# Second w1 piece loaded behind chunk 0's loads, and the first w1 unit's fields loaded by ScalarE in three transfers

### What does this kernel compute?

```python
# 39 embedding tables, rows of 32 floats, gathered by ids (512 x 39)
e = stack([tbl_f[ids[:, f]] for f in range(39)], axis=1)      # 512 x 39 x 32
hidden = x = e
for i in range(3):                                            # LAYER_SIZE 200, 200, 200
    z = einsum('bmd,bnd->bmnd', x, hidden).reshape(B, -1, D)  # all products field x hidden
    cur = relu(einsum('bcd,co->bod', z, W[i]) + b[i][None, :, None])
    hidden, direct = (cur[:, :100], cur[:, 100:]) if i < 2 else (cur, cur)
    finals.append(direct)
z = sum(concatenate(finals, axis=1), axis=-1)                 # 512 x 400
h = relu(concatenate([z, dense_ctx], axis=1) @ W_top1 + b_top1)
h = relu(h @ W_top2 + b_top2)
y = h @ W_top3
```

### What does the change do?

The load of the second w1 piece (600 KB) moves from ScalarE's queue at the start to SyncE's queue behind chunk 0's last pair load. Its split moves from ahead of chunk 0's products to behind unit 1 (the last of chunk 0). The fields of the first w1 unit (7 field tiles, 882 KB) are no longer one transfer on SyncE's queue behind all pair loads, but three on ScalarE's queue (2, 2 and 3 tiles) behind the last units of chunks 1, 2 and 3. VectorE waits for two more transfers there, and in units whose z_lo goes first a weight split now stands ahead of the next products.

```diff
+SPLIT_BEHIND[END_UNIT[0] - 1] = FIRST_PIECE[1] + 1
...
+FIRST_FIELDS_BEHIND = {END_UNIT[1] - 1: (0, 2), END_UNIT[2] - 1: (2, 2), END_UNIT[3] - 1: (4, UNIT - 4)}
+
+def part_loaded(g, part):
+    extra = len(FIRST_FIELDS_BEHIND) - 1 if g % GRID_SLOTS == 0 and part == 0 else 0
+    return 16 * (PART_DMAS[part] * (g // GRID_SLOTS + 1) + extra)
...
             load_pairs(sp, 0, (1,))
+            load_raw(sp, FIRST_PIECE[1] + 1)
             for c in range(1, CHUNKS):
                 if c + 1 < CHUNKS:
                     store_x(sp, c + 1)
                 load_pairs(sp, c, (2, 0, 1))
-            load_fields(0, 0, 0, UNIT, 0)
             wait_stored(0)
             load_hidden(0, 0, 0)
-            load_fields(0, 0, UNIT, FIELD_TILES[0] - UNIT, 1)
+            load_fields(sp, 0, 0, UNIT, FIELD_TILES[0] - UNIT, 1)
...
-            for n in range(EARLY_PIECES):
-                load_raw(act, FIRST_PIECE[1] + n)
+            load_raw(act, FIRST_PIECE[1])
             for n in range(W0_PIECES + 1):
                 split_hi(n)
             load_pairs(act, 0, (2, 0))
-            split_hi(FIRST_PIECE[1] + 1)
             for k in range(len(UNITS)):
                 make_hi(k)
+                if k in FIRST_FIELDS_BEHIND:
+                    start, count = FIRST_FIELDS_BEHIND[k]
+                    act.wait_ge(x_stored[0], 16 * len(STORES[0]))
+                    load_fields(act, 0, 0, start, count, 0)
...
-            for n in range(EARLY_PIECES):
-                split_lo(FIRST_PIECE[1] + n)
+            split_lo(FIRST_PIECE[1])
             make_products(0)
             for k in range(len(UNITS)):
                 if k in LO_FIRST:
                     finish_unit(k)
+                    if k in SPLIT_BEHIND:
+                        split_lo(SPLIT_BEHIND[k])
                 if k + 1 < len(UNITS):
                     make_products(k + 1)
                 if k not in LO_FIRST:
                     finish_unit(k)
-                if k in SPLIT_BEHIND:
-                    split_lo(SPLIT_BEHIND[k])
+                    if k in SPLIT_BEHIND:
+                        split_lo(SPLIT_BEHIND[k])
```

More of the change, by code:

```diff
@@ L383, in wait_results_read, with load_fields @@
                 pe.wait_ge(results_read[p % BANK_SLOTS], read)
+        def load_fields(engine, g, grid, start, count, part):
+            slot, c = g % GRID_SLOTS, PASSES[GRID_PASSES[g]][1]
+            rows = x_rows[c, 0:GROUPS[grid] * FIELD_TILES[grid], :].rearrange("(g i) s -> g i s", i=FIELD_TILES[grid])
+            rows = rows[:, start:start + count, :].rearrange("g i s -> g (i s)")
+            place = FIELD_TILES[0] * grid + start
+            engine.dma_start(fields[slot][0:ROWS[grid], place:place + count].rearrange("p i s -> p (i s)"),
+                         rows.unsqueeze(0).to_broadcast([LANES[grid], GROUPS[grid], count * CHUNK])
+                         ).then_inc(grid_loaded[slot][part], 16)
         @block.sync
@@ L396, in load_hidden @@
                              ).then_inc(grid_loaded[slot][part], 16)
[L398 to L406, removed]
             def wait_stored(g):
@@ L420, in load_grid @@
                     sp.wait_ge(units_mixed, END_OF_GROUP[EARLY_GROUPS - 1])
-                load_fields(g, 0, 0, UNIT, 0)
+                load_fields(sp, g, 0, 0, UNIT, 0)
                 wait_stored(g)
                 load_hidden(g, 0, 0)
-                load_fields(g, 0, UNIT, FIELD_TILES[0] - UNIT, 1)
+                load_fields(sp, g, 0, UNIT, FIELD_TILES[0] - UNIT, 1)
                 load_hidden(g, 1, 2)
-                load_fields(g, 1, 0, FIELD_TILES[1], 2)
+                load_fields(sp, g, 1, 0, FIELD_TILES[1], 2)
             sp.dma_start(all_ids[:], ids).then_inc(ids_loaded, 16)
@@ L443, in _ @@
             load_hidden(0, 1, 2)
-            load_fields(0, 1, 0, FIELD_TILES[1], 2)
+            load_fields(sp, 0, 1, 0, FIELD_TILES[1], 2)
             load_raw(sp, FIRST_PIECE[1] + 4)
@@ L628, in wait_inputs @@
                     part = PARTS[n]
-                    dve.wait_ge(grid_loaded[g % GRID_SLOTS][part], 16 * PART_DMAS[part] * (g // GRID_SLOTS + 1))
+                    dve.wait_ge(grid_loaded[g % GRID_SLOTS][part], part_loaded(g, part))
             def make_products(k):
```

### Where does the old version spend its time?

One profiled execution on the slowest core, in us unless ns is written; L12 is line 12 of the kernel. 1 busy time (PEld: TensorE's weight loads), 2 busy tenths in 40 slices (PEclk: granted clock), 3 DMA queues, 4 the chain that ended last, 5 costly groups with the idle time before them and its releaser, 6 DMA issues.

```text
span 378.3 us, 6047 instructions; the slowest of 8 cores (371.2 to 378.3 us)
## 1 busy us (share of the span) xinstructions
PE 347.2 (92%) x2359; PEld 343.8 (91%) x2359; DVE 341.2 (90%) x240; ACT 232.4 (61%) x645; POOL 25.4 (7%) x25
## 2 busy tenths in 40 slices
PE   0049979988999999999999999999999999999997
PEld 0049969988999999999999999999999999999997
DVE  0479869999999999999999999999999999999952
ACT  1424646945766676767676756576766666666742
POOL 4886000000000000000000000000000000000000
PEclk9999998999999999999999999999999999999999
DMA  7576579989294929393928192987464555550000
GB/s 178 148 188 170 135 203 270 231 255 261 58 266 149 252 85 263 108 268 100 271 73 271 41 259 72 261 214 190 130 160 137 153 146 143 149 142 2 0 2 0
DMA packets 26703, 60.58 MB, mean 160 GB/s; under 512 B 9308, under 2 KB 15792, under 8 KB 26572
## 3 DMA queue, kind: packets, MB, share of 16 engines
q1 hardware_dynamic: 22940, 55.34, 53.9%
q10 hardware_dynamic: 3096, 4.55, 4.0%
q0 software_dynamic: 640, 0.32, 0.7%
HBM read 57.79 MB, written 2.40 MB: 159 GB/s over the span
## 4 chain that ended last, share of the span: by engine, by line
PE 76%; SPq 7%; DMA 6%; DVE 5%; POOL 2%; issue 2%; ACT 0%; ACTq 0%
PE mix L734 72%; SPq L367 4%; DMA fields<-x_rows 4%; SPq L359 3%; DVE z_lo L659 2%; POOL gathered L478 2%; PE mix L774 2%; DMA gathered<-table,table_rows 2%; DVE z L652 1%; DVE w_split L616 1%; DMA all_ids<-ids 1%; PE mix L787 1%; PE mix L753 1%; PE mix L822 0%; DVE copied L666 0%
## 5 line engine op out<-in xcount | busy, mean ns | idle before, releaser
L734 PE MATMUL mix<-w_split,z_hi 126*128 126x400 f32 (+2 forms) x1080 | 217.7, 350 | 24.1 <-ACT z_hi L495 24.1
L734 PEld LDWEIGHTS mix<-w_split,z_hi 126*128 126x128 f32 (+2 forms) x1080 | 193.4, 190 | 24.1 <-issue 24.1
L495 ACT ACTIVATE z_hi<-z 126x1792 fp32r<-126x1792 f32 (+4 forms) x95 | 135.8, 1432 | 92.6 <-DVE z L652 72.5
L659 DVE TENSOR_TENSOR z_lo<-z,z_hi 126x1792 fp32r<-126x1792 f32 (+4 forms) x95 | 159.3, 1680 | 0.8 <-ACT z_hi L495 0.8
L652 DVE TENSOR_TENSOR z<-fields,hidden 126x1792 f32<-126x1792 f32 (+3 forms) x81 | 144.4, 1783 | 4.8 <-PE mix L734 3.9
L734 PEld LDWEIGHTS mix<-w_split,z_lo 126*128 126x128 f32 (+2 forms) x1080 | 135.0, 193 | 7.7 <-DVE z_lo L659 7.6
L734 PE MATMUL mix<-w_split,z_lo 126*128 126x200 f32 (+2 forms) x1080 | 136.4, 276 | 5.0 <-DVE z_lo L659 5.0
L546 ACT ACTIVATE mix<-mix,bias 100x32 f32<-100x32 f32 x176 | 45.0, 258 | 0.0
L546 ACT ACTIVATION_READ_ACCUMULATOR mix<-mix,bias 100x1 f32 x176 | 36.4, 207 | 0.0
L502 ACT ACTIVATE copied<-mix 128x400 f32<-128x400 f32 x23 | 11.6, 503 | 24.4 <-PE mix L734 24.0
L478 POOL DMA_INDIRECT gathered<-table,table_rows x20 | 25.0, 1248 | 6.1 <-issue 5.8
(11 more groups left out here) (36 smaller groups left out, 47.6 us busy)
## 6 DMA issues: line engine op xcount, KB each, us to landing
fields<-x_rows SPq DMA_DIRECT2D x16, 882.0 KB
fields<-x_rows SPq DMA_DIRECT2D x16, 756.0 KB
fields<-x_rows SPq DMA_DIRECT2D x16, 640.0 KB, 11.3
hidden<-hidden_rows SPq DMA_DIRECT2D x16, 252.0 KB
pairs<-x_rows SPq DMA_DIRECT2D x7, 351.0 KB
w_raw<-w SPq DMA_DIRECT2D x3, 700.0 KB, 12.6
hidden<-hidden_rows SPq DMA_DIRECT2D x16, 128.0 KB, 9.0
w_raw<-w SPq DMA_DIRECT2D x3, 600.0 KB, 12.6
```

Source lines behind the costliest of these rows:

```text
L495: act.activation(z_hi[slot_of(k)][area(k)], z[slot_of(k)][area(k)], ACT.Copy).then_inc(hi_made, 1)
L659: dve.tensor_tensor(z_lo[slot_of(k)][area(k)], z[slot_of(k)][area(k)], z_hi[slot_of(k)][area(k)].bitcast(F32), ALU.subtract).then_inc(lo_m ...
L734: mm = pe.matmul(place[:, b, 0:len(halves) * MIX], part[slot_of(k)][rows, place_of(k) + i, P * b:P * (b + 1)], w[layer][rows, halves[0]:ha ...
```

### How long did it take before?

| what | value |
| --- | --- |
| time, median of 3 runs | 377.27 us (377.09 to 379.14) |
| the profiled execution's own time | 380.11 us |
| its span, slowest core (core 0) | 378.3 us |
| spans of cores 0 to 7 | 378.3, 373.6, 374.3, 373.5, 375.7, 373.8, 371.2, 377.4 us |
| TensorE matmul busy | 347.2 us (92%) |
| VectorE busy | 341.2 us (90%) |
| ScalarE busy | 232.4 us (61%) |
| bytes moved on core 0 | 60.58 MB, mean 160 GB/s |

### What was predicted before the run?

VectorE was taken to set the pace from layer 0's first products until well into layer 1. Split + 1.4, earlier start - 1.0, field waits - 0.1 made + 0.3 us, so 377.6 us, range 374.3 to 380.0.

### What happened to the run time?

Run time stayed within half a per cent, up by 0.47%.

The changed kernel takes 379.76 us (median of 14 runs, 378.32 to 381.56); the kernel before, timed beside it, takes 377.64 us. The ratio is 1.0047, with a 95% interval of 1.0025 to 1.0069. So it is slower by about 1.8 us (0.47% of 377.64 us), clear of the noise.

What follows compares the result with a forecast made beforehand.

Steps and rivals of the forecast that it cites:

- Chunk 0 starts about 1 us earlier on the late cores.: At the start of layer 0: 600 KB less in flight lets chunk 0 start about 1 us earlier, counted as - 1.0 us.
- The split costs 1.4 us of VectorE's time.: Behind chunk 0 on VectorE: the moved w1 split delays the end, counted as + 1.4 us for the slowest core.
- The early fields win 0.1 us.: Before layer 1: loading the first w1 unit's fields earlier shortens waits for them, counted as - 0.1 us.
- The other side: At the start: chunk 0 comes 2.5 us earlier on the slowest cores, chunk 6's 3.04 us wait halves; time 374.7 us.
- The opposite risk: Behind chunk 0: the second w1 piece lands late and stalls ScalarE; no size given.

### Why was the prediction right in its direction and too small in its size?

The forecast was 377.6 us, 0.3 us slower, with a range of 374.3 to 380.0 us. Measured were 379.76 us, with a ratio of 1.0047. The time lies in the range, 0.2 us below its upper end, and on the forecast side, but the loss is about six times the forecast one (1.8 against 0.3 us). The forecast was the small remainder of three terms: + 1.4 us for the split, - 1.0 us for an earlier start, - 0.1 us for the fields. By the mean spans the parts measure + 0.5, + 1.05 and + 0.5 us. So the last two had the wrong sign, the first was too large by 0.9 us, and that error hid part of the others: that the sign of the sum came out right is in part luck.

**The main cause.** The load of the second w1 piece, 600 KB, moved out of the start, where VectorE cannot yet make products, into the stretch in which VectorE waits for the pair loads. At the start it put off the issue of chunk 0's pair loads by about 1 us; beside them it made them land 1.9 us later (5.54 against 3.60 us after their issue). Two kernels that differ in this load's place alone, with the split in its new place and the fields as before, had mean spans (over all cores of all timed runs) of 375.09 ± 0.16 us (loaded at the start) and 376.14 ± 0.17 us (loaded behind chunk 0's pairs). That is 1.05 us, beside the 1.52 us by which the changed kernel's mean span (376.09 us) exceeds that of before (374.57 us, timed in another batch). Put behind chunk 1's pairs instead, the piece left the mean span at 376.00 us: chunk 0 then started at 19.80 us on average, but later pairs, mostly chunk 1's, were waited for 2.28 us.

**"Chunk 0 starts about 1 us earlier on the late cores."** This is the step that failed. Half of it came true: with 600 KB less in flight at the start, the rows were gathered and stored sooner, and chunk 0's pair loads were issued at 14.39 us on average instead of 15.89 us. But they then took 5.31 us to land instead of 3.71 us, and the first products started at 21.50 us instead of 21.38 us. The late cores gained no more: two of the eight started past 23.5 us, where one had before. That the piece now stood beside chunk 0's pairs was named and then priced at nearly nothing; it took back the whole 1.5 us. The Trainium skill, page "DMA: Bandwidth & Descriptors", section "Issuing engines are not separate DMA queues", says that transfers started by ScalarE and SyncE end up on the same 16 DMA engines and interleave. The trace agrees: chunk 0's pairs are in good part on ScalarE's queue, the piece is on SyncE's, and on core 1 the engines were 99% busy from 20 to 25 us.

**"The split costs 1.4 us of VectorE's time."** The prediction had VectorE run almost without a gap there. The split does take VectorE's time there, but its cost was put too high. Moving the split's place alone raised the mean span by 0.5 us (375.09 against 374.57 us); the slowest core's time, 379.55 us at a ratio of 1.0028, does not resolve it. VectorE was not as full in layer 0 as its rows looked: it waited some 0.8 us on most cores for a copy by ScalarE, and the split fills that wait. Of the 0.5 us, only 0.2 us are left on the cores whose mean granted TensorE clock stayed at 0.9975 or more (374.66 against 374.48 us); the rest goes with more cores at a lower clock (13 of 96 against 9 of 272). Behind the last unit of layer 0, where nothing was left to fill, the same split cost 1.3 us.

**"The early fields win 0.1 us."** Right that there was little to win, 0.33 us of waits for fields and hidden rows on average. It missed what they cost: 882 KB beside the pair loads raised the waits for pairs from 0.58 to 1.71 us when they were moved alone, and the mean span by 0.5 us, with no measurable change in time (ratio 1.0004, 0.9980 to 1.0029). The parts do not add up: 1.57 us for the whole w1 move and 0.52 us for the fields make 2.09 us, and the changed kernel loses 1.52 us; why they overlap was not tested.

**The other side** (chunk 0 2.5 us earlier on the slowest cores, time 374.7 us) did not come. Kernels with the piece behind chunk 1's pairs or behind all pairs did start chunk 0 1.2 to 1.6 us earlier, and took 379.5 to 381.0 us. Chunk 1's pair loads did not move with chunk 0's: on average their issue began at 19.0 to 19.6 us in all eight kernels, while that of chunk 0's lay between 14.2 and 15.9 us. Where chunk 0 started early, VectorE stood idle before later pairs instead, so the early start did not reach the end. The opposite risk, that the piece lands late and stalls ScalarE, did not come either: in the changed kernel's trace ScalarE made its half of the split on every core without a wait for the piece.

**What stays open.** With the piece behind the pair loads of all chunks, products started at 20.19 us, the piece stood beside no pair load, and the kernel took 380.95 us, with a mean span 1.76 us above that of before (376.32 against 374.56 us). The late split explains 1.3 us of it. The rest, waits for pairs of 1.67 us and the lower clock on some cores, fits with pairs that do not come faster just because VectorE asks for them earlier; what holds them (the gathers, SyncE's issues in order, or the early fields) was not isolated.

### What carries over to other kernels?

Bytes moved out of a start in which nothing can compute are not saved but put somewhere else: ask which loads set the pace there, and price the collision before the earlier start. A forecast that is the small remainder of larger terms can have the right sign by luck. An earlier first product counts only if the second and third chunk's data come earlier too. Where the metric is the slowest of eight cores, compare the spans of all cores over all runs: one profiled execution of each kernel had the wrong sign here.

### What did the runs show of the hardware?

- TensorE's granted clock fell after short gaps in its work, on single cores. With the piece loaded behind all pairs, core 2's TensorE was busy 2.29 of the 4 us from 34 us on, with no recorded gap longer than 1.23 us, and the clock was 0.50, the 1.2 GHz level, from 38 to 42 us. In the timed runs, cores with a mean granted clock under 0.9975 were 3% of all in the kernel before (9 of 272; 1 of 80 and 7 of 120 in the two other batches), 12% in the changed kernel (13 of 112) and 14% with the split's place moved alone (13 of 96). Their spans were longer by 1.9 us in the changed kernel (377.75 against 375.88 us), though part of that is the waits that made the gaps. The Trainium skill, page "TensorE: Matmul & The Clock Gate", section "HAM oscillation — how this bites in real kernels", tells of a matmul loop that waits some 3 to 5 us for each of its loads: the engine is throttled and starts the next tile at the low clock. The trace here shows the same fall, but after shorter gaps.
- On the same core 2, with the piece behind all pairs, TensorE's matmuls stood apart between 32.6 and 37.3 us, with gaps of up to 1.23 us that no recorded wait ended. VectorE too stood idle for 0.69 us there, until 35.31 us, with no recorded releaser. What made these gaps is not known.
- Chunk 0's pair loads took 3.6 to 3.9 us from the end of their issue to VectorE's use in the six kernels without the 600 KB load right behind them, and 5.3 to 5.5 us in the two with it (averages over eight cores). Chunk 1's took 4.2 to 5.1 us on the seven cores that waited for them with that load right behind them, and 2.7 to 3.1 us on three cores that waited for them without it.
